# A graph network's first attention layer computed transposed, with the preparation of its operands spread among the first tiles

### What is the reference?

```python
q = query @ Wq.T
k = query @ Wk.T
v = query @ Wv.T
scores = jnp.concatenate([q, k], axis=1) @ a.T
scores = jax.nn.leaky_relu(scores, negative_slope=SLOPE)
scores = jnp.where(invocation_matrix == 0, jnp.float32(NEG), scores)
attn = jax.nn.softmax(scores, axis=-1)
return attn @ v
...
x = x + _L0_gnn_ref(_layernorm(x, axis=-1), adj, L0_gnn_Wq, L0_gnn_Wk, L0_gnn_Wv, L0_gnn_a)
```

### What was edited?

- The product is transposed. `parts` (three bf16 pieces of normalised x itself, not of v) is stationary, and the 0/1 tile of 512 rows is moving: per tile 2 blocks of columns x 3 pieces, 6 matmuls of 512 columns into one PSUM bank per group. The last of the 128 features is replaced by a column of ones, which yields the count; since a normalised row adds up to zero, that feature is the negative sum of the others, and it is folded into Wv (`fold`). A finished group is copied to SBUF by ACT (`take_group`) and multiplied by Wv (`product`, 4 matmuls), which gives rows again.
- The score of a row no longer comes from a matmul: DVE multiplies xln by a row that TensorE has spread (`spread_row`, `scores`). The total is made from a sum of xln over the blocks (`reduce_rows`, `sum_rows`, `spread_total`).
- x arrives in two halves; the weights are issued by ACT instead of SP. DVE measures the first half, normalises 8 blocks, folds the weights, normalises 4 more and makes the first pieces, and then begins with the tiles. The second half's measurement, the normalising and the splitting are spread among the first 32 tiles. ACT makes the first and second piece, DVE the third (`first_part`, `second_part`, `third_part`, with `first_rest` between).
- The first 32 tiles alternate between groups 0 and 1 (`TILES0`).
- There are three 0/1 buffers instead of two.
- The closing of group k begins at tile `CLOSE[k]` and is spread over 11 tiles by the table `AT`; it needs no adding of pieces.

```diff
-        split = view(work, 0, [NB, VW], BF16, 2)
-        stage_at = (NB * VW * 2 + 63) // 64 * 64
+        parts = view(work, 0, [NPART, NB, D], BF16, 2)
...
+        NCONN = 3
+        conn = sb("conn", [P, 2, JT, GR], BF16)
...
+            third = c1.enter_context(nc.sbuf_tensor("third_conn", [P, JT, GR], BF16))
+            conns = [conn[:, 0, :, :], conn[:, 1, :, :], third[:, :, :]]
...
-            PARTS = (2, 3, 3, 2, 1, 1, 1, 3, 1, 1, 1, 2, 4, 4)
+            PARTS = (1, 3, 2, 1, 1, 1, 3, 1, 1, 1, 2, 4, 4)
...
+            AT = {5: (0,), 6: (1,), 7: (2,), 8: (3, 4), 9: (5,), 11: (6,), 12: (7, 8), 13: (9, 10), 14: (11,), 15: (12,)}
+            TAKE_AT, PRODUCT_AT, EXP_AT = 3, 4, 10
+            PREPARE_AT, TAKE_WEIGHTS_AT, ROW_AT, TAKE_ROW_AT = 7, 15, 20, 27
+            REDUCE_AT, SUM_AT = (1, 3, 4, 5), 6
+            CLOSE = (37, 48, 59, 70, 85, 101, 117)
+            TILES0 = [(g, c) for c in range(NT) for g in (0, 1)] + [(g, c) for g in range(2, NG) for c in range(NT)]
...
-                sp.dma_start(X[:, :, :], x.rearrange("(b p) d -> p b d", p=P)).then_inc(x_in, 16)
...
+                for h in range(2):
+                    sp.dma_start(X[:, h * HALF:(h + 1) * HALF, :], x[h * HALF * P:(h + 1) * HALF * P, :].rearrange(
+                        "(b p) d -> p b d", p=P)).then_inc(x_in[h], 16)
+                for n, (g, c) in enumerate(TILES0):
...
+                for dst, src in ((wq_s, wq), (wk_s, wk), (wv_s, wv), (wf_s, wf),
...
+                    act.dma_start(dst, src).then_inc(weights_in, 16)
...
+                def first_part(g):
+                    blocks = slice(g * GB, (g + 1) * GB)
+                    act.wait_ge(xln_ready, g + 1)
+                    act.activation(parts[:, 0, blocks, 0:ONE], xln[:, blocks, 0:ONE], ACT.Copy).then_inc(part1, 1)
+                def second_part(g):
+                    blocks = slice(g * GB, (g + 1) * GB)
+                    act.wait_ge(rest_ready, g + 1)
+                    act.activation(parts[:, 1, blocks, 0:ONE], rest[:, g % 2, :, 0:ONE], ACT.Copy).then_inc(part2, 1)
...
+                def take_total():
+                    act.wait_ge(total_col, 1)
+                    act.activation(small_col[:, 1:2], ps[:, 7, 128:129], ACT.Copy).then_inc(total_taken, 1)
+                    act.wait_ge(total_psum, 1)
+                    act.activation(total[:, :], ps[:, 7, 256:256 + D], ACT.Copy).then_inc(total_ready, 1)
+                def take_group(g):
+                    act.wait_ge(conn_free, NCONN + number(g, NT - 1) + 1)
+                    if g >= 1:
...
+                    act.activation(oT0, ps[:, g % 2, :], ACT.Copy).then_inc(oT_ready, 1)
...
+                first_part(0)
+                first_part(1)
+                second_part(0)
+                second_part(1)
+                for q in range(NG):
+                    if q + 2 < NG:
+                        first_part(q + 2)
+                    for n in range(4 * q, 4 * q + 4):
+                        if n % 4 == 3 and q + 2 < NG:
+                            second_part(q + 2)
+                        sign(n)
+                        if n == TAKE_WEIGHTS_AT:
+                            take_weights()
+                        if n == TAKE_ROW_AT:
+                            take_row()
+                for n in range(4 * NG, NG * NT):
+                    g, c = TILES0[n]
+                    sign(n)
+                    if g == 2 and c == SUM_AT + 2:
+                        take_total()
+                    if g == 2 and c in (TAKE_AT - 1, TAKE_AT):
+                        take_group(c - TAKE_AT + 1)
+                    if g >= 3 and c == TAKE_AT:
+                        take_group(g - 1)
+                    for k, at in closing(g, c):
+                        if g >= 2 and at == EXP_AT:
+                            weights(k)
+                take_group(NG - 1)
...
-                            for b in range(GB):
-                                last = pe.matmul(ps[:, 4 * h + b, 0:VW], conn[:, c % NCONN, j, b * P:(b + 1) * P],
-                                                 split[:, c * JT + j, :], start=(c + j == 0),
-                                                 stop=(c == NT - 1 and j == JT - 1))
...
-                for b in range(NB):
-                    last = pe.matmul(ps[:, 7, 0:VW], ones_bf[:, :], split[:, b, :],
...
+                def tile(n):
+                    g, c = TILES0[n]
+                    if g >= 2 and c == 0:
+                        pe.wait_ge(oT_ready, g - 1)
+                    if g == 0 and (c * JT) % GB == 0:
+                        pe.wait_ge(split_ready, c * JT // GB + 1)
+                    pe.wait_ge(conn_ready, n + 1)
+                    for j in range(JT):
+                        for t in range(NPART):
+                            last = pe.matmul(ps[:, g % 2, :], parts[:, t, c * JT + j, :],
+                                             conns[n % NCONN][:, j, :], start=(c + j + t == 0),
+                                             stop=(c == NT - 1 and j == JT - 1 and t == NPART - 1))
+                    last.then_inc(conn_free, 1)
...
+                def product(g):
+                    pe.wait_ge(oT_ready, g + 1)
+                    if g >= 2:
+                        pe.wait_ge(vals_taken, g - 1)
+                    for b in range(GB):
+                        last = pe.matmul(vals[g % 2][:, b, 0:D + 1], oT0[:, b * P:(b + 1) * P], wst[:, :],
+                                         start=True, stop=True)
+                    last.then_inc(vals_psum, 1)
...
+                for n in range(NG * NT):
+                    g, c = TILES0[n]
+                    tile(n)
+                    if n == PREPARE_AT:
+                        prepare()
+                    if n == ROW_AT:
+                        spread_row()
+                    if g == 2 and c == SUM_AT + 1:
+                        sum_rows()
+                    if g == 2 and c == SUM_AT + 2:
+                        spread_total()
+                    if g == 2 and c in (PRODUCT_AT - 1, PRODUCT_AT):
+                        product(c - PRODUCT_AT + 1)
+                    if g >= 3 and c == PRODUCT_AT:
+                        product(g - 1)
+                product(NG - 1)
...
+                def measure_x(h, part):
+                    cut = slice(h * HALF, (h + 1) * HALF)
+                    blocks = list(range(h * HALF, (h + 1) * HALF))
+                    if part == 0:
+                        dve.wait_ge(x_in[h], 16)
+                    if part < 2:
+                        for b in blocks[part * HALF // 2:(part + 1) * HALF // 2]:
+                            ch.add(dve.bn_stats(st6[:, b, :], X[:, b, :]))
+                    else:
...
+                        for b in blocks:
+                            ch.add(dve.bn_aggr(mv[:, b, :], st6[:, b, :]))
...
+                        ch.link(dve.tensor_scalar(v_col[:, cut], mv[:, cut, 1], EPS, None, ALU.add))
+                        emit_rsqrt(dve, ch.link, v_col[:, cut], y_col[:, cut], t_col[:, cut], u_col[:, cut], 2)
...
+                    if g >= 2:
+                        dve.wait_ge(split_ready, g - 1)
+                    dve.tensor_tensor(rest[:, g % 2, :, 0:ONE], xln[:, blocks, 0:ONE], parts[:, 0, blocks, 0:ONE],
+                                      ALU.subtract).then_inc(rest_ready, 1)
...
+                    dve.wait_ge(part2, g + 1)
+                    dve.tensor_tensor(parts[:, 2, blocks, 0:ONE], rest[:, g % 2, :, 0:ONE],
+                                      parts[:, 1, blocks, 0:ONE], ALU.subtract).then_inc(split_ready, 1)
...
+                def fold():
+                    dve.wait_ge(weights_in, 16 * 8)
...
+                    ch.link(dve.tensor_reduce(a_col[:, 4:5], wtmp, AX_X, ALU.add))
...
+                def reduce_rows(q):
+                    cut = slice(q * D // 4, (q + 1) * D // 4)
+                    dve.tensor_reduce(acc_k[:, cut], xln[:, :, cut].rearrange("p b d -> p d b"), AX_X,
+                                      ALU.add).then_inc(acc_reduced, 1)
+                def scores(g):
+                    blocks = slice(g * GB, (g + 1) * GB)
+                    dve.wait_ge(row_ready, 1)
+                    ch.link(dve.tensor_tensor(prod, xln[:, blocks, :], ws_bc.unsqueeze(1).broadcast_to([P, GB, D]),
+                                              ALU.mult))
+                    ch.link(dve.tensor_reduce(s_col[:, blocks], prod, AX_X, ALU.add))
...
-                        dve.wait_ge(conn_free, g * NT + NT + NCONN)
+                        dve.wait_ge(vals_psum, g + 1)
+                        lk.add(dve.tensor_copy(cnt, vals_g[:, :, D]))
...
+                    if i == 11:
+                        for b in range(GB):
+                            xb = X[:, g * GB + b, :]
+                            lk.add(dve.scalar_tensor_tensor(xb, vals_g[:, b, 0:D], al[:, b:b + 1], xb,
+                                                            ALU.mult, ALU.add))
```

(45 more changed lines are left out.)

279 lines of the change are left out of this document (109 added, 170 removed).

### What did one profiled run look like?

The page is one execution under the profiler, slowest core; times in us unless marked ns, Lnnn a source line. Parts: engine busy times, 40 slices in busy tenths (PEclk is TensorE's granted clock), DMA queues, the critical chain, the costliest instruction groups (busy, mean ns, idle before and its releaser), DMA issues. The chain is left out here.

```text
span 1255.2 us, 23460 instructions
## 1 busy us (share of the span) xinstructions
PE 1003.3 (80%) x5695; PEld 689.4 (55%) x5695; DVE 1035.7 (83%) x4295; ACT 797.8 (64%) x1349; POOL 470.3 (37%) x419
## 2 busy tenths in 40 slices
PE   1699999647777777777777775989999999998992
PEld 1455555346666666666666664944444443555661
DVE  5857877798999999999999999378898999863444
ACT  0457777357787777778777774255565646474551
POOL 0000000066565655656565663000007070667652
PEclk9899999869999999999999999589999999999996
DMA  5189999499999900000000000000016011123316
GB/s 180 48 293 390 382 377 391 164 211 207 204 199 204 196 2 0 0 0 0 0 0 0 0 0 1 1 2 1 1 40 196 1 34 35 41 78 86 86 49 205
DMA packets 121919, 135.03 MB, mean 108 GB/s; under 512 B 7509, under 2 KB 100313, under 8 KB 121856
## 3 DMA queue, kind: packets, MB, share of 16 engines
q1 hardware_dynamic: 116128, 121.62, 36.3%
q0 software_dynamic: 4576, 8.47, 2.1%
q10 hardware_dynamic: 1152, 4.19, 0.9%
HBM read 85.36 MB, written 49.87 MB: 108 GB/s over the span
## 5 line engine op out<-in xcount | busy, mean ns | idle before, releaser
L614 POOL TENSOR_TENSOR work<-work 128x512 f32<-128x512 f32 x240 | 302.5, 1272 | 207.2 <-ACT work L571 202.5
L655 DVE SCALAR_TENSOR_TENSOR work<-ps,work 128x128 f32<-128x128 f32 x928 | 282.1, 341 | 0.2 <-issue 0.2
L541 PE MATMUL ps<-ident,work 128*128 128x128 f32 x960 | 153.8, 290 | 155.0 <-ACT work L580 151.0
L549 PE MATMUL ps<-wz,work 128*128 128x128 f32 x1920 | 245.8, 281 | 3.5 <-DVE X L671 2.2
L1555 PE MATMUL ps<-work 128*128 128x512 f32 x512 | 235.0, 602 | 13.6 <-DVE work L1791 13.6
L549 PEld LDWEIGHTS ps<-wz,work 128*128 128x128 f32 x1920 | 232.2, 194 | 7.2 <-issue 2.5
L680 DVE BATCH_NORM_STATS2 ps<-work 128x6 f32<-128x128 f32 x960 | 216.1, 285 | 3.7 <-ACT work L580 3.6
L571 ACT ACTIVATE work<-work 128x512 f32<-128x512 f32 x240 | 150.9, 631 | 103.4 <-DVE work L655 82.6
L541 PEld LDWEIGHTS ps<-ident,work 128*128 128x128 f32 x960 | 102.6, 142 | 200.5 <-ACT work L580 116.8
L1420 ACT ACTIVATE work<-mask 128x1024 bf16<-128x1024 int8 x128 | 132.4, 1053 | 78.2 <-DVE work L1791 75.7
L1791 DVE SCALAR_TENSOR_TENSOR work<-work,FF 128x1024 f32<-128x1024 f32 x128 | 163.5, 1281 | 22.5 <-PE ps L1555 18.3
(11 more groups left out here) (256 smaller groups left out, 1078.1 us busy)
## 6 DMA issues: line engine op xcount, KB each, us to landing
work<-in_adj_dram SPq DMA_DIRECT2D x128, 512.0 KB, 5.6
xs_d<-work SPq DMA_DIRECT2D x36, 1040.0 KB, 17.1
mask<-xs_d SPq DMA_DIRECT2D x79, 65.0 KB, 1.8
mask<-in_L_ffn_w_dram SPq DMA_DIRECT2D x2, 2048.0 KB, 11.7
mask<-y_d ACTq DMA_DIRECT2D x8, 512.0 KB, 6.6
out_dram<-X SPq DMA_DIRECT2D x8, 256.0 KB, 6.5
y_d<-mask POOLq DMA_INDIRECT x79
xs_d<-work POOLq DMA_INDIRECT x48, 2.7
```

The costliest lines, as they stand in the source:

```text
L541: last = pe.transpose(ps[:, 4 + g % 2, b * P:(b + 1) * P], sN[:, g % 4, b, :], ident[:, :])
L549: last = pe.matmul(ps[:, g % 4, b * D:(b + 1) * D], sT[:, g % 4, b, :], wz[:, :], start=True, stop=True)
L614: pool.tensor_tensor(hN[:, rows(g), :], hN[:, rows(g), :], tN[:, g % 2, :, :], ALU.add).then_inc(g_ready, 1)
L655: ins = dve.scalar_tensor_tensor(hN[:, g * GB + b, :], ps[:, g % 4, b * D:(b + 1) * D], y, c100, ALU.mult, ALU.add)
```

### How fast was the old version?

| what | value |
|---|---|
| median of 3 runs | 1257.72 us |
| the profiled execution's own time | 1256.92 us |
| its span | 1255.2 us |
| busy PE, DVE, ACT, POOL | 1003.3, 1035.7, 797.8, 470.3 us |
| last instruction of the first layer (DVE L449) ends | 246.58 + 0.87 us |

### Faster or slower?

The edit saved 2.4% of the run time.

The changed kernel takes 1227.46 us (median of 4 runs, 1226.57 to 1228.72) beside 1257.40 us for the kernel before (4 runs, 1257.00 to 1257.82): a ratio of 0.9763 with a 95% interval of 0.9746 to 0.9779, 29.9 us faster. The profiled execution took 1227.76 us, with a span of 1226.0. Forecast: 1228.

The account below looks back on a forecast made before the run. Before: a DVE, TensorE and ACT chain to 56.84 us, then TensorE bound. Forecast: 22.8 + 50.05 + 136.3 + 8.6 gives layer end 217.8 against 247.45, 29.6 us less, so 1228 us; 8 in 10 for 1220 to 1239.

Parts of the forecast that it names:

- The start: Layer's beginning to first 0/1 tile: first half of x lands at 8.0 us, tiles start at 22.8, some 34 earlier.
- The first 32 tiles: Tiles 0 to 31, alternating groups 0 and 1: 50 us, 4 of them waits, ending at 72.9 us.
- The walk: First eight tiles stepped through: two cold tiles at 2.6 us, others 1.304, 4 us of waits, end at 17.15.
- Tile rate: Each tile's 6 matmuls of 512 columns on TensorE: 1.304 us against 1.31 before, no gain.
- The other 96 tiles: Tiles after the first 32: 125.2 + 8.1 + 0.5 + 2.5 = 136.3 us, last tile ending at 209.2.
- DVE's total: DVE's work per 16 later tiles: 22.0 us against TensorE's 22.0, level up to tile 82, then slack.
- ACT's holds: Among the other 96 tiles, `take_group` for group 1 and `take_total` hold ACT about 5 us each.
- The tail: From the last tile to the layer's end: 8.6 us against 8.67 before, level.
- Behind the layer: Everything after the first layer, 1008 us: runs the same code.
- DVE becomes the bound: Rival, 18%: DVE instructions cost full durations, 24 us per 16 tiles for 22; 1238 us in all.
- The supply of tiles: Rival, 7%: ACT held, mask tiles late at tile 32 and behind tile 41, 4 us each; 1236 us.
- The clock stays low: Rival, 5%: first 32 tiles all at TensorE's 1.2 GHz, 2.6 us each, 36 us lost; 1264 us, slower.

Follow-up runs that it names:

- second profile: The changed kernel run and profiled once more, with no edit: 1229.16 us, ratio 0.9777 to the kernel before.

### Why was the prediction right, and where it was not?

**The start** was forecast by its terms and holds: x at 7.7 us (8.0), the first matmul at 22.2 (22.8). The single transfer shows that the term is worth what the chain says, 1 us for 1 us.

**The first 32 tiles** were forecast to end at 72.9 and ended at about 72.1. Inside, terms missed both ways. The walk had the two first tiles cold, at 5.2 us, and no other; in the changed kernel's first profile they took 4.21, and the seventh and eighth were cold too (4.23 us for two). In the second profile it was 5.40 and no second fall. And the five small matmuls of the weights took 0.84 us (39.78 to 40.62) and not 1.3. Waits in the first eight tiles were 3.8 us, 4 forecast.

**Tile rate.** Two tiles take 2.60 us in the timeline (29.21 to 31.81), so 1.30 each; forecast 1.304. No gain there, as forecast.

**The other 96 tiles** were given 136.3 us and took 136.0 (72.1 to 208.1). DVE's reduces were sized at 1.1 to 1.3 us and take 1.9, so that the rows did not carry over: their 384 elements were taken as a cost per element without regard to the stride. The waits nevertheless came to 3.4 us in all (3.1 for DVE, 0.3 for ACT), 2.5 forecast. What covered the bursts was the third buffer, of which the prediction said only that it takes them up "in part"; it is worth 11.6 us. Right in the number, and thin in the reason: I had weighed DVE's total (22.0 for 22.0) where the bursts decide. ACT's holds were forecast at about 5 us each; `take_group` held it for 6.0 us and `take_total` for 2.5 and 1.4, and DVE's first wait for a transfer behind them, 0.35 us, came only at 105 us. So they cost nothing that shows.

**The tail** took 8.24 us, 8.6 forecast (its terms add to 8.7).

**Behind the layer** the forecast had "the same code", and no change. That step failed. The layer's end was forecast 29.6 us earlier and came 31.1 earlier, and 1.9 us of that were lost behind it. The wait for TensorE's queue went from 2.28 to 5.29 us, a loss of 3.0. From the layer's end to that wait the changed kernel was 3.0 us quicker, behind it 2.0 slower; for neither does a run show the cause, and among the profiles without filler what lies behind the layer varies from 1008.6 to 1011.9 us. The whole, 29.2 less, agrees with the forecast of 29.6 only because an error of 1.5 us in the layer and one of 1.9 behind it cancel; that is luck.

**The rivals.** "DVE becomes the bound": it did not; leaving out 18.6 us of its work gains only 4.4. "The supply of tiles": not in this kernel; with four buffers DVE waits 19.1 us for it, of which little reaches TensorE. "The clock stays low": the granted clock was 0.83 between 30 and 40 us in one execution and 1.00 in another, and 1.00 from 40 us on in both, so the forecast of 1.00 from 28 us on held in one of the two; tiles of 512 columns whose PSUM bank changes with each tile did not make it swing while TensorE had no waits, and the falls seen in the loop came behind waits of 2.3 to 3.0 us. By the rule of the Trainium skill that was weighed ahead ("TensorE: Matmul & The Clock Gate", "A second HAM failure mode: psum-queue depth-cycling") it would have; the trace does not agree.

### What carries over to other kernels?

Where a preparation stands ahead of a loop that another engine bounds, let only its first pieces stand ahead, feed the loop in an order that asks for them slowly, and give it one buffer more than the balance of totals asks for, since bursts decide and not sums. Measure a stage by its own end and not by the kernel's time alone: here 40 more matmuls went with a wait 750 us later that was 3 us shorter, in a stage that they have nothing to do with.

### What did the runs show of the hardware?

- A DVE reduce of 128x1024 elements took 1907 ns with a stride of 512 bytes and 1211 ns over adjacent elements.
- GpSimd took about 1.3 us for a subtraction and multiplication on 128x128 (DVE 0.27) and 1.54 us for an addition on 128x512 (DVE 0.69), and DVE's subtractions on 128x508 lengthened from 683 to 829 ns beside it.
- After the same wait of 2.44 us TensorE's next two tiles took 4.23 us in one execution and 3.1 in another of the same kernel; the two first tiles had taken 4.21 us in the one and 5.40 in the other. 1.4 us saved there were lost again by the end of the layer.
- A wait for TensorE's queue at one barrier was 5.3 to 5.8 us in eleven profiles with 25 packets on the instruction queue, and 2.3 to 2.4 us in three with 26 or 28; two of these three differ from kernels of the eleven by 40 matmuls ahead of it alone.
